# Eight completion rings instead of four for the DMAs of a transformer layer

## The chip, the cores and the metric

The kernel runs on the 8 cores of one Trainium2 chip. Each core takes one of the 8 batch entries of x (2048 tokens, 1024 channels) and the same weights; the cores exchange nothing. The metric is the device time of one execution in microseconds, that of the slowest core. A core has a matrix engine (PE, with its weight loads shown apart as PEld), VectorE (DVE), ScalarE (ACT), GpSimd (POOL) and SyncE (SP). SP and POOL issue the DMA transfers here.

## The reference

One post-norm layer: attention with learned relative positions (clipped at 32), a residual and a layer norm, then a feed-forward part with quantized activations and ternary weights, a depthwise convolution of width 3 along the tokens and a SiLU, again with residual and norm. Cut to what matters:

```python
def attn(x, Wq, Wk, Wv, Wo, b_o, rel_k_emb, rel_v_emb):   # 16 heads of 64
    Q, K, V = (x @ Wq.T), (x @ Wk.T), (x @ Wv.T)          # split into heads
    rel_idx = clip(pos[None, :] - pos[:, None], -32, 32) + 32
    scores = (Q K^T + einsum('bihd,ijd->bhij', Q, rel_k_emb[rel_idx])) / 8
    a = softmax(scores)
    ctx = a V + einsum('bhij,ijd->bihd', a, rel_v_emb[rel_idx])
    return ctx @ Wo.T + b_o

def ffn(x, w1, conv_w, conv_b, w2):                       # 1024 -> 4096 -> 1024
    h = bit_linear(x, w1)       # x rounded to 8 bits per token, w1 to -1, 0, 1
    h = silu(depthwise_conv1d(h, conv_w, conv_b))         # padding 1 and 1
    return bit_linear(h, w2)

x = layernorm(x + attn(x, ...))
x = layernorm(x + ffn(x, ...))
```

## The kernel before

**Stages.** The program loads and transposes x, converts the four attention weights to bf16 and transposes them through DRAM, and quantizes w1 and w2 and transposes them the same way. Attention follows, by pairs of heads: projections of one pair, then for each head a band near the diagonal and the main part by 16 blocks of keys. After attention (`post_attention`) the context is normalized and projected with Wo: four blocks of 512 tokens, in each eight chunks of the context (`ctxc`, two buffers in turn, one DMA each) times eight output blocks, so 64 matmuls a block of tokens, ahead of them eight matmuls with zeros, behind them eight VectorE instructions (L1074) that add the residual. Then come the first layer norm, the quantization of x, the feed-forward part, the second layer norm and the output.

**The feed-forward part** (`ffn`) takes 16 regions of 128 tokens. In each it first goes over the 32 chunks of 128 hidden channels. A chunk `hc` is eight matmuls with w1 (line 1274, shown in the profile as L311, since `mm` records them) into one of four banks of psA, bank `hc % 4`; three VectorE steps that apply the convolution's taps (L1295, L1301, L1317; in the first region L1285 with L1287 in place of the first, in the last one L1308 and L1313 in place of the third); the SiLU on ScalarE (L1322); and two VectorE steps that keep the running maximum of the absolute value (L1333, L1337; in chunk 0 only L1327). Then the scales of the region are worked out, and 32 chunks of w2 follow, each with a DMA of 256 KB into one of two buffers `w2Tc`, two VectorE steps (L1380, L1385) and eight matmuls. A store of the region to DRAM and a load of the next one end it.

**How the order is set.** Nothing is scheduled: the class `Builder` holds one list for each engine, and `emit` appends each instruction to the list of its engine in the order in which the Python code comes to it. An instruction has a list of waits, (semaphore, value) pairs that the instructions before it returned. PE, ACT and DVE have one semaphore each. The DMAs of SP and of GpSimd have `NRING` semaphores each (`sp0`, `sp1`, ... and `gp0`, `gp1`, ...), taken in turn; a DMA also waits for the DMA that used its semaphore before, so at most `NRING` transfers of a queue are under way. `build` leaves out a wait whose value this engine has waited for before.

**The relays.** `emit` first reduces the waits to one for each semaphore, in the order of their first appearance. When more than `FOLD_LIM` (7) are left, it takes the first seven away and puts a relay in their place:

```python
while len(waits) > self.FOLD_LIM:
    head, waits = waits[:self.FOLD_LIM], waits[self.FOLD_LIM:]
    waits = waits + [self._relay(head)]
```

A relay is a memset of two elements of `relay_buf` on VectorE (L286). It is appended to VectorE's list at this moment, waits there for the seven semaphores, and the instruction then waits for the relay. ScalarE's waits for PE always go through such a relay. The w1 matmuls wait for the eight loads of w1T (`tw1`), for the stage before (`dep`), for the chunk four back (`conv_done`) and for the last store of a region (`w2last`).

Of the kernel before, what the change touches and what calls it, by code (L numbers as in the profile page):

```python
# [14 lines left out]


class Builder:
    NRING = 4
    FOLD_LIM = 7

    def __init__(self):
# [23 lines left out]
    def emit(self, eng, waits, fn, inc=1):  # L45
# [14 lines left out]
        if eng in ("sp", "gp"):  # L60
            r = self.ring_idx[eng]
            self.ring_idx[eng] = (r + 1) % self.NRING
            sem = f"{eng}{r}"
# [12 lines left out]
    def dma_totals(self, eng):  # L76
        return [(f"{eng}{r}", self.val.get(f"{eng}{r}", 0))
                for r in range(self.NRING) if self.val.get(f"{eng}{r}", 0)]

# [21 lines left out]
class Prog:  # L101
# [1344 lines left out]
    def build_all(self, stage=9):  # L1446
# [33 lines left out]
        if stage >= 8:  # L1480
# [6 lines left out]
        names = ["pe", "act", "dve", "gpc"] + \  # L1487
            [f"sp{r}" for r in range(Builder.NRING)] + \
            [f"gp{r}" for r in range(Builder.NRING)]
        with ExitStack() as ctx:  # L1490
# [44 lines left out]
```

How the kernel before makes its waits and increments, by code:

```python
            def body(engine):  # L82
                waited = {}
                for waits, fn, inc, sem_name in self.q[eng_name]:
                    for (sname, sval) in waits:
                        if waited.get(sname, -1) < sval:
                            engine.wait_ge(sems[sname], sval)
                            waited[sname] = sval
                    inst = fn(engine)
                    if inc > 0:
                        assert inst is not None, f"{eng_name} step returned None"
                        inst.then_inc(sems[sem_name], inc)
```

## Time and profile before

| | us |
|---|---|
| median of 3 runs | 8160.69 (8155.07 to 8175.54) |
| the profiled execution | 8171.04 |
| its span on core 1, the slowest | 8169.3 |
| spans of the 8 cores | 8122.3 to 8169.3 |
| PE busy | 3157.3 (39%) |
| VectorE busy | 2449.9 (30%) |
| ScalarE busy | 818.0 (10%) |
| mean share of the DMA queue of SP | 15.4% |

Busy time is the time in which an engine executes instructions; registers, branches, semaphores and the issue of DMAs aren't counted. No engine is busy for half of the span. The page also follows the chain of work that ended last back from the last instruction: DMA 30% of the span, PE 29%, VectorE 22%, ScalarE 7%. The granted clock of PE, as a share of 2.4 GHz, is 0.60 in the mean on each core. Numbers in the trace are microseconds from the start of the span unless marked ns. In a row of a timeline the value in brackets is how long the engine sat idle before the row, with what ended the wait. Rows that show several like instructions in a row give their count behind x, and the busy time of all.

### The profile page before, as it was taken

What the parts mean: (1) busy time and instruction counts of PE and PEld (TensorE: products, weight loads), DVE (VectorE), ACT (ScalarE), POOL (GpSimd) and SP (SyncE); (2) the same over time, 40 slices, a digit from 0 to 9 for tenths busy, and PEclk for the clock granted to TensorE, in tenths of its full rate; (3) what the DMA queues carried; (4) which work ended last, traced back from release to release, by engine and by line L of the source; (5) the groups of instructions that cost most, each with busy time, mean ns of one, the idle gap of its engine ahead of it and who ended that gap; (6) DMA issues with size and microseconds to landing.
All of it is one profiled execution on the core that took longest, in us unless ns stands there. A gap on an engine that the chain in (4) does not pass through costs nothing.

```text
span 8169.3 us, 56908 instructions; the slowest of 8 cores (8122.3 to 8169.3 us)
## 1 busy us (share of the span) xinstructions
PE 3157.3 (39%) x16008; PEld 1666.8 (20%) x16008; DVE 2449.9 (30%) x7301; ACT 818.0 (10%) x1159; POOL 240.0 (3%) x375
## 2 busy tenths in 40 slices
PE   1000004544445454545454337134444444434443
PEld 1000001211212121212121112023333333333321
DVE  2044201111111111111111441735444544444434
ACT  0000002111111111111111001000000000000000
POOL 0000000000000000000000000000000000000000
PEclk9999995555555555555555558555555555555556
DMA  2563350000000000000000110131122122112221
GB/s 77 137 213 131 120 132 32 26 31 27 30 29 30 29 30 29 30 29 26 29 26 29 55 35 26 37 97 47 52 74 61 47 60 73 55 47 70 70 83 41
DMA packets 325521, 469.63 MB, mean 57 GB/s; under 512 B 157904, under 2 KB 205312, under 8 KB 315648
## 3 DMA queue, kind: packets, MB, share of 16 engines
q1 hardware_dynamic: 298960, 378.04, 15.4%
q0 software_dynamic: 26256, 87.96, 3.2%
q8 instruction: 138, 2.26, 0.1%
q14 instruction: 167, 1.37, 0.1%
HBM read 308.19 MB, written 132.51 MB: 54 GB/s over the span
## 4 chain that ended last, share of the span: by engine, by line
DMA 30%; PE 29%; DVE 22%; issue 10%; ACT 7%; DVEq 1%; SPq 1%; POOL 0%; ACTq 0%; POOLq 0%
PE psA L311 14%; PE psB L311 13%; DMA w2Tc<-stg_w2t 8%; ACT au L864 6%; DMA wstg<-w_in 3%; DMA wskew<-band_f 3%; DVE cbuf L1295 2%; DMA band_f<-fband 2%; DMA wbf<-stg_w 2%; DVE cbuf L1301 2%; DVE cbuf L1317 2%; PE psA L318 2%; DMA x_tm<-x_in 1%; DVE rstat L1012 1%; DVEq L87 1%
## 5 line engine op out<-in xcount | busy, mean ns | idle before, releaser
L311 PE MATMUL psA<-xbf,w1T 128*128 128x130 bf16 (+1 forms) x4096 | 504.2, 304 | 880.8 <-DVE cbuf L1317 574.5
L311 PE MATMUL psB<-au,v_tm 128*67 128x512 bf16 (+6 forms) x1280 | 485.8, 543 | 757.4 <-DVE au L883 757.4
L311 PE MATMUL psB<-xq2c,w2Tc 128*128 128x128 bf16 x4096 | 514.3, 306 | 481.0 <-DMA w2Tc<-stg_w2t 474.5
L864 ACT ACTIVATE au<-psA 128x2048 bf16<-128x2048 f32 x256 | 480.5, 1877 | 1434.7 <-DVE relay_buf L286 1434.7
L311 PEld LDWEIGHTS psA<-xbf,w1T 128*128 128x128 bf16 x4096 | 399.8, 138 | 986.5 <-issue 986.4
L311 PEld LDWEIGHTS psB<-xq2c,w2Tc 128*128 128x128 bf16 x4096 | 397.7, 138 | 607.8 <-issue 607.4
L286 DVE MEMSET relay_buf<- 1x2 f32 x677 | 40.6, 60 | 1426.4 <-PE psA L311 1274.9
L311 PEld LDWEIGHTS psB<-au,v_tm 128*67 128x67 bf16 x1280 | 177.5, 167 | 1073.3 <-issue 1066.8
L1322 ACT ACTIVATE h2reg<-cbuf 128x128 f32<-128x128 f32 x512 | 158.8, 310 | 2328.2 <-DVE cbuf L1317 2176.2
L1380 DVE TENSOR_TENSOR cbuf<-h2reg,psA 128x128 f32<-128x128 f32 x512 | 148.0, 289 | 645.9 <-PE psB L311 642.6
L311 PE MATMUL psA<-xbf,wqp 128*128 128x512 bf16 x256 | 74.3, 462 | 681.7 <-DMA wvp<-stg_vt 647.2
L318 PE MATMUL psA<-ident,au_band 128*128 128x128 bf16 x736 | 119.1, 296 | 534.3 <-DVE au_band L760 505.6
L311 PE MATMUL psA<-q_pair,klo 64*128 64x512 bf16 (+4 forms) x640 | 274.6, 551 | 0.0
L311 PE MATMUL psA<-q_pair,khi 64*128 64x512 bf16 (+4 forms) x640 | 257.3, 525 | 0.0
L1333 DVE TENSOR_TENSOR cbuf<-cbuf,h2reg 128x128 f32<-128x128 f32 x496 | 144.6, 292 | 256.0 <-ACT h2reg L1322 256.0
L1295 DVE TENSOR_SCALAR cbuf<-psA,cwc,cbc 128x128 f32<-128x128 f32 x480 | 194.5, 405 | 76.0 <-PE psA L311 76.0
L875 DVE TENSOR_TENSOR au<-au,mask_hi 128x128 bf16<-128x128 bf16 (+1 forms) x256 | 56.8, 222 | 533.1 <-ACT au L864 533.1
L1301 DVE SCALAR_TENSOR_TENSOR cbuf<-psA,cwc,cbuf 128x128 f32<-128x128 f32 x512 | 179.6, 351 | 56.3 <-DVE cbuf L1295 3.7
L776 DVE COPY abT<-psA 128x384 bf16<-128x384 bf16 (+1 forms) x256 | 89.3, 349 | 321.4 <-PE psA L318 321.4
L311 PE MATMUL psB<-abT,v_tm 128*65 128x128 bf16 x736 | 124.9, 304 | 155.8 <-DVE abT L776 155.8
L1317 DVE SCALAR_TENSOR_TENSOR cbuf<-psA,cwc,cbuf 128x128 f32<-128x128 f32 x480 | 168.0, 350 | 52.5 <-DVE cbuf L1301 3.2
L318 PEld LDWEIGHTS psA<-ident,au_band 128*128 128x128 bf16 x736 | 58.3, 117 | 615.0 <-issue 615.0
(208 smaller groups left out, 3509.8 us busy)
## 6 DMA issues: line engine op xcount, KB each, us to landing
w2Tc<-stg_w2t SPq DMA_DIRECT2D x512, 256.0 KB
wstg<-w_in SPq DMA_DIRECT2D x64, 1024.0 KB
band_f<-fband POOLq DMA_DIRECT2D x64, 384.0 KB, 2.9
auband_d<-au_band POOLq DMA_DIRECT2D x64, 384.0 KB, 2.6
wskew<-band_f POOLq DMA_DIRECT2D x48, 384.0 KB, 3.8
x_tm<-x_in SPq DMA_DIRECT2D x32, 512.0 KB
stg_w<-wbf SPq DMA_DIRECT2D x32, 512.0 KB
stg_w2t<-wbf SPq DMA_DIRECT2D x32, 256.0 KB
```

The lines of the kernel that those rows point to most:

```text
L87: engine.wait_ge(sems[sname], sval)
L311: lambda e: e.matmul(out, lhsT, rhs, start=start, stop=stop),
L318: lambda e: e.matmul(out, in_, idn[0:P, 0:P], start=start, stop=stop, is_transpose=True),
L776: ev = b.emit("dve", trs, lambda e, i=i, wd=wd: e.tensor_copy(self.abT[:, i * BAND_L: i * BAND_L + wd], self.psA[:, i * 512: i * 512 + wd ...
L864: lambda e, au0=au0: e.activation(self.au[:, au0:au0 + S], self.psA[:, 0:S], AF.Exp, scale=self.inv8))
L1012: trc = b.emit("dve", tg + [tprev], lambda e: e.reciprocal(self.rstat[0:2, :], self.rstat_raw[0:2, :]))
L1295: e.tensor_scalar(self.cbuf[:, c1s:c1s + RW], slot[:, o0 - 1:o0 - 1 + RW], self.cwc[:, hc * 3:hc * 3 + 1], self.cbc[:, hc:hc + 1], ALU.mul ...
L1301: c2s=c2s, o0=o0: e.scalar_tensor_tensor(self.cbuf[:, c2s:c2s + RW], slot[:, o0:o0 + RW], self.cwc[:, hc * 3 + 1:hc * 3 + 2], self.cbuf[:, ...
L1317: c2s=c2s, o0=o0: e.scalar_tensor_tensor(self.cbuf[:, c1s:c1s + RW], slot[:, o0 + 1:o0 + 1 + RW], self.cwc[:, hc * 3 + 2:hc * 3 + 3], self ...
L1322: tsil = b.emit("act", [tc_], lambda e, hc=hc, c1s=c1s: e.activation(self.h2reg[:, hc * RW:(hc + 1) * RW], self.cbuf[:, c1s:c1s + RW], AF. ...
L1333: e.tensor_tensor(self.cbuf[:, CB_H:CB_H + RW], self.cbuf[:, CB_H:CB_H + RW], self.h2reg[:, hc * RW:(hc + 1) * RW], ALU.max))
L1380: lambda e, hc=hc: e.tensor_mul(self.cbuf[:, CB_Q:CB_Q + RW], self.h2reg[:, hc * RW:(hc + 1) * RW], self.psA[0:128, 0:RW]))
```

## The change

`NRING` goes from 4 to 8. The names of the semaphores follow from it, eight `sp` and eight `gp`; the limit of the fold stays at seven.

```diff
 class Builder:
-    NRING = 4
+    NRING = 8
     FOLD_LIM = 7
```

The rings of all DMAs are dealt out anew by it, and so are the semaphores that stand in the lists of waits. The instructions of ACT, POOL and SP and their order are the same; those of PE are too, with other waits. VectorE's list gets more relays: 5127 where there were 677. Counted by the line that asks for them, 4096 of the new ones are for the w1 matmuls (one each), 256 for the matmuls of the output projection, 32 for its matmuls with zeros, 32 for its loads of `ctxc`, 32 for VectorE's evacuations of K, and 2 stand elsewhere.

VectorE's list in the first region of the feed-forward part, from the end of one chunk to the start of the next (L1333 and L1337 belong to the chunk before, L1285 and L1287 to the next):

```order
 L1333 TENSOR_TENSOR cbuf<-cbuf,h2reg 128x128
 L1337 SCALAR_TENSOR_TENSOR cbuf<-h2reg,cbuf 128x128
+L286 MEMSET relay_buf 1x2 x8
 L1285 TENSOR_SCALAR cbuf<-cbc 128x1
 L1287 TENSOR_SCALAR cbuf<-psA,cwc,cbc 128x127
```

Eight relays now stand between the last step of one chunk and the first of the next; the other instructions keep their order.

PE's list at the start of the feed-forward part, before (the first rows are the end of the quantization of x; the waits in brackets are those that are left after the repeated ones are dropped):

```order
L311 MATMUL psA<-srow,ones_r1f 128x512
L311 MATMUL psB<-arow,ones_r1f 128x512
L311 MATMUL psA<-xbf,w1T 128x129 [waits s_sp3,s_sp0,s_sp1,s_sp2,s_dve]
L311 MATMUL psA<-xbf,w1T 128x129 x31
L311 MATMUL psA<-xbf,w1T 128x129 [waits s_dve]
L311 MATMUL psA<-xbf,w1T 128x129 x7
```

and in the changed kernel:

```order
L311 MATMUL psA<-srow,ones_r1f 128x512
L311 MATMUL psB<-arow,ones_r1f 128x512
L311 MATMUL psA<-xbf,w1T 128x129 [waits s_sp2,s_dve]
L311 MATMUL psA<-xbf,w1T 128x129 [waits s_dve] x255
L318 MATMUL psA<-identf,cbuf 128x128 [waits s_dve]
L318 MATMUL psB<-identf,stat 2x128 [waits s_dve]
```

Before, the first four chunks (32 matmuls) stood behind one wait, and from the fifth on the first of eight waited for VectorE. Now each of the 256 matmuls of a region waits for VectorE, seven of the SP semaphores having gone into the relay.

VectorE's list in the output projection, from the last steps ahead of it to the residual of the second block of tokens:

```order
 L1031 TENSOR_TENSOR x_tm<-ctxc,psB 128x512
 L1035 TENSOR_TENSOR ctxc<-x_tm,psA 128x512
+L286 MEMSET relay_buf 1x2 x80
 L1074 SCALAR_TENSOR_TENSOR x_f<-psA,boc,x_f 128x512 x4
 L1074 SCALAR_TENSOR_TENSOR x_f<-psB,boc,x_f 128x512 x4
+L286 MEMSET relay_buf 1x2 x80
```

Ahead of each block's residual stand 80 relays: 8 for the matmuls with zeros, 8 for the loads and 64 for the matmuls, in the order of the code. Among those of the matmuls, six of the eight chunks have in their relays the semaphore of the load of `ctxc` that the chunk reads.

## Rows read from the trace of the kernel before

**Rows 1.** Page, costliest groups: instruction, count | busy us, mean ns | idle before, releaser

```profile
L311 PE MATMUL psA<-xbf,w1T 128*128 128x130 bf16 (+1 forms) x4096 | 504.2, 304 | 880.8 <-DVE cbuf L1317 574.5
```

**Rows 2.** Waits of 5340 to 7913 us: us in total, times, longest us

```profile
PE psA L311 <- DVE cbuf L1317: 574.5, 397, 2.2
PE psB L311 <- DMA w2Tc<-stg_w2t: 474.5, 465, 2.9
...
DVE cbuf L1295 <- PE psA L311: 76.0, 22, 5.5
...
SPq L87 <- PE psB L311: 2109.9, 480, 94.9
...
SPq L87 <- DMA x_d<-x_tm: 45.6, 15, 3.6
```

**Rows 3.** Timeline, one w1 chunk: start us, us, engine, instruction [idle before, releaser]

```profile
6002.53 0.41 DVE L1295 TENSOR_SCALAR cbuf<-psA,cwc,cbc 128x128 f32<-128x128 f32 x1
...
6003.94 0.31 ACT L1322 ACTIVATE h2reg<-cbuf 128x128 f32<-128x128 f32 x1 [2.12 <-DVE cbuf L1317]
6003.96 0.79 PEld L311 LDWEIGHTS psA<-xbf,w1T 128*128 128x128 bf16 x8 [1.65 <-issue]
6003.99 1.03 PE L311 MATMUL psA<-xbf,w1T 128*128 128x130 bf16 x8 [1.41 <-DVE cbuf L1317]
6004.35 0.29 DVE L1333 TENSOR_TENSOR cbuf<-cbuf,h2reg 128x128 f32<-128x128 f32 x1 [0.51 <-ACT h2reg L1322]
6004.76 0.29 DVE L1337 SCALAR_TENSOR_TENSOR cbuf<-h2reg,cbuf 128x128 f32<-128x128 f32 x1
6004.96 0.41 DVE L1295 TENSOR_SCALAR cbuf<-psA,cwc,cbc 128x128 f32<-128x128 f32 x1
```

**Rows 4.** All instructions on relay_buf: duration ns min/median/max, first and last start us

```profile
L286 DVE MEMSET relay_buf<- x677: 60/60/60, 1216.4 to 8168.9; 1x2 f32 x170
```

**Rows 5.** Timeline, second load of x, transposes behind relays

```profile
4500.55 0.29 DVE L446 COPY x_f<-psA 128x128 f32<-128x128 f32 x1 [0.72 <-PE psA L318]
4500.79 0.06 DVE L286 MEMSET relay_buf<- 1x2 f32 x1
...
4501.01 0.45 PE L318 MATMUL psA<-identf,x_tm 128*128 128x128 f32 x1 [0.57 <-DVE relay_buf L286]
```

**Rows 6.** Timelines, one block of the first region, and the second's start

```profile
5348.65 0.61 PE L311 MATMUL psA<-xbf,w1T 128*128 128x129 bf16 x8 [1.56 <-DVE cbuf L1317]
...
5505.67 1.89 PE L311 MATMUL psA<-xbf,w1T 128*128 128x130 bf16 x16 [10.26 <-DMA x_d<-x_tm]
...
5506.81 0.41 DVE L1295 TENSOR_SCALAR cbuf<-psA,cwc,cbc 128x128 f32<-128x128 f32 x1 [4.93 <-PE psA L311]
```

**Rows 7.** Timeline at the start, two small VectorE copies in a row

```profile
16.96 0.14 DVE L394 COPY rk64c<-rel 64x1 f32<-64x1 f32 x1
17.02 0.14 DVE L396 COPY rk0c<-rel 64x1 f32<-64x1 f32 x1
```

**Rows 8.** Windows: length, busy us (count) of PE, PEld, DVE, ACT, POOL, PEclk, DMA share, GB/s

```profile
4962.50:4989.50 27.00, 20.45 (x72) 7.40 (x72) 4.80 (x9) 0.00 (x0) 0.00 (x0) 0.81 0.13 39
...
5313.00:5343.00 30.00, 0.41 (x5) 0.44 (x6) 0.00 (x0) 0.00 (x0) 0.00 (x0) 0.50 0.91 301
...
6000.00:7000.00 1000.00, 419.48 (x3254) 320.82 (x3252) 468.20 (x1553) 64.19 (x207) 5.81 (x12) 0.51 0.20 57
```

**Rows 9.** Timeline of the output projection, PE

```profile
4949.50 1.02 PE L311 MATMUL psA<-ctxc,woT 128*128 128x512 bf16 x4 [0.35 <-DMA ctxc<-ctxn_d]
...
4950.36 1.03 PE L311 MATMUL psB<-ctxc,woT 128*128 128x512 bf16 x4
...
4953.82 1.02 PE L311 MATMUL psA<-ctxc,woT 128*128 128x512 bf16 x4 [0.42 <-DMA ctxc<-ctxn_d]
```

**Rows 10.** Waits of SP's queue, 0 to 150 us

```profile
SPq L87 <- DMA cwc<-cw_in: 3.2, 3, 2.7
SPq L87 <- DMA cbc<-cb_in: 3.2, 8, 0.7
```

## The prediction, made before the changed kernel was run

> **What bounds the kernel now.** I read the page first, then the waits of the feed-forward stretch, then its timeline, because the change alters only how waits are handed out. The page charges most of PE's idle time ahead of the w1 matmuls to VectorE [rows 1]. In the waits of 5340 to 7913 us [rows 2] PE waits 574.5 us in 397 places for VectorE's third convolution step, and 474.5 us in 465 places for the w2 chunk. SP's queue, in turn, waits 2109.9 us for PE and only 45.6 us for a transfer: it is held by buffers coming free, not by its ring. VectorE waits 76.0 us in only 22 places for the w1 matmuls, so in this stage it almost never waits for PE. The timeline shows why [rows 3]. A hidden chunk (128 of the 4096 hidden channels) is eight matmuls, three VectorE steps, one ScalarE step and two more VectorE steps. PE works four chunks ahead, in the four banks of psA, so its block (1.03 us) lies beside VectorE's steps. VectorE's own round, from one L1295 at 6002.53 to the next at 6004.96, sets the pace: **2.43 us a chunk**, 512 chunks.
>
> **What the change does.** With eight rings a list of tokens from SP's queue can name eight semaphores. `emit` folds a list of more than seven into a relay: a memset on VectorE, put at that point of VectorE's program, on which the instruction then waits. Relays go from 677 [rows 4] to 5127 by the order; 4096 of the 4450 new ones belong to the w1 matmuls, one for each. The semaphores in them were met long ago, but the relay stands behind everything that VectorE was given before it, and the last of that is L1337 of the chunk before. So PE can't run ahead at all: matmuls of chunk n start after chunk n-1 is wholly finished on VectorE. What was parallel becomes a ring.
>
> **The new round, step by step.**
> - First VectorE step of a chunk to the end of L1337: 6002.53 to 6004.76 + 0.29 = 6005.05, so 2.52 us [rows 3]. Nothing in it changes: the ScalarE step between is already waited for.
> - End of a VectorE step, through a relay, to the matmul behind it: the kernel before has this pattern where x is loaded again [rows 5]. The copy ends at 4500.55 + 0.29 = 4500.84, its relay at 4500.85, the matmul starts at 4501.01: 0.17 us.
> - Start of eight w1 matmuls to the first VectorE step that reads them: at the start of a region VectorE does wait for them, 5505.67 to 5506.81, 1.14 us [rows 6]. At the lower clock the block itself is 1.03.
> - Sum 2.52 + 0.17 + 1.14 = **3.83 us instead of 2.43, +1.40 a chunk**.
>
> The first chunk of each of the 16 regions is exposed before too, so 31 x 16 = 496 chunks pay: 496 x 1.40 = 694 us. The first chunk pays only for the relay hop, under 0.2 us x 16 = 3 us. The other seven relays of a chunk cost nothing extra: one memset takes 60 ns [rows 4], small VectorE instructions start 0.06 us apart even when each raises a semaphore [rows 7], so all eight are out after 0.5 us, while PE needs them 0.13 us apart for 1.03 us and VectorE would be waiting for PE anyhow. If their spacing were 0.13 us or more, they would begin to pace PE.
>
> Behind the new wait on PE nothing else is queued but the next matmuls; the queue that could be hurt through it, SP's w2 loads, waits for later matmuls and moves with them. The w2 stage itself has no folded list (its loads need four semaphores of SP and PE's), so its roughly two us a chunk stay.
>
> The page on VectorE of the Trainium skill (VectorE: DVE Perf Modes, section The DRAIN you can't avoid) says that an operation doesn't start until the one before has emptied the pipe. In the rows of the x load [rows 5] the relay starts at 4500.79, 0.05 us before the copy's end. By the page a relay would begin and end later by that much, 0.05 x 496 = 25 us more; the trace decides and the sum stays.
>
> **PE's clock.** The half level (1.2 GHz; granted 0.51 over 6000 to 7000 us [rows 8]) holds now with PE busy 0.42 of the time there. The new round leaves it busy 1.03 of 3.83, so I see no reason for it to rise. Right after a long run of matmuls one block took 0.61 instead of 1.03 [rows 6], which prices the other case.
>
> **The output projection.** Its 256 matmuls, its 32 zeroing matmuls and its 32 loads of ctxc get relays too, 80 for each of four column blocks. Now a chunk there takes (4953.82 - 4949.50) / 2 = 2.16 us, and a load comes 2.43 us after the block that freed its buffer (block end 4950.36 + 1.03 = 4951.39, next use 4953.82) [rows 9]. In the changed order, six of the eight relay groups of a column block wait on VectorE for the landing of the current chunk's load, and the relay of the next load stands behind them: the loads no longer overlap. A chunk then takes a whole load and two hops, about 2.4 + 0.4 = 2.8 us, + 0.64 x 32 = 20 us. Ends: 0 if two loads in flight gave nothing, 45 us if PE also falls to its lower clock (0.81 granted now [rows 8]), where eight matmuls of 512 columns would take some 3.4 us. I take 20, since the load row is the nearest.
>
> **Small terms.** 32 further relays ahead of the K evacuations, about 0.1 us each with the hop: 3 us. What the longer ring gives: SP's queue waited 3.2 + 3.2 us for its own tiny loads at the start [rows 10], which would go; -6 us. In the weight stages the buffers and not the ring hold SP, and the transposes wait for each other by token: 0. The w1T load has eight transfers in flight instead of four, but on engines already 0.91 busy [rows 8]: 0.
>
> **Sum.** The profiled execution took 8171.0 us; + 694 + 3 + 20 + 3 - 6 = 8885. The median of the runs is 10.3 us under the profiled execution, so 8875 us.
>
> **The term that rows don't show** is what it costs PE to have a wait on every matmul. Lowest: nothing, or slightly below if the block's modelled 1.14 is pessimistic. Highest by the rows: weight load and matmul no longer overlap, (0.79 + 1.03) instead of 1.03 for eight [rows 3], +0.78 x 496 = 387 us. I take nothing: seven of the eight relays are done well before PE gets to them. The page TensorE: Matmul & The Clock Gate of the Trainium skill (section Architectural detail: the array is 16× 32×32, not 1× 128×128) says that PE's queue can pull weight loads ahead of matmuls in flight. Eight loads busy for 0.79 us inside a block of 1.03 agree with that; by this rule the term is nothing so long as the waits are met, and no run here shows whether a wait on the load ends the pulling.
>
> **Rivals.**
> - *Waits break PE's overlap* (above): every chunk pays 0.78 us more. 8875 + 387 = 9262 us. It decides if a block of eight stretches from 1.03 towards 1.8 us. For it: 4096 new waits, never seen on such matmuls. Against: they are met. Chance 0.12.
> - *Relays only take VectorE's time*: if PE were in fact not held back (the relays passed before it asks), the cost is 8 x 0.06 = 0.48 us on VectorE's round, 512 x 0.48 = 246, so 8161 + 246 + 20 = 8427 us. Against: PE asks four chunks early, so the relay is always the late one. Chance 0.04.
> - *PE at full clock*: blocks of 0.61, 0.42 x 496 = 208 us back, 8667 us. Against: more idle time than now. Chance 0.03.
> - *Faster*: the loads of w2 are held by a ring of four and stream with eight. Place: the 474.5 us that PE waits for w2Tc; if all of it goes, 8161 - 475 = 7686 us. It would have to be that SP's issue waits for a transfer of its own; the waits show PE instead (480 of them) [rows 2], and that VectorE's relays don't bite. It decides from the point where the ring releases later than the matmuls of two chunks back. Chance 0.03.
> - *The change does nothing* (the folded waits are all met and cost no order): about 8155 us, chance 0.03.
>
> **How the numbers follow.** The forecast has 0.75. Its own range: 1.40 a chunk may be 1.2 to 1.65 (595 to 820 us) and the projection 0 to 45, so 8760 to 9020. A fifth may stay outside; most of what is left lies in the first rival, whose milder half (a few tens of ns a matmul) I take in: 8765 to 9100. A change under 0.3% (24 us) can't be told from none. Slower 0.94 (forecast and the first three rivals), same 0.03, faster 0.03.
>
> **What would show it.** In the changed profile VectorE's L1295 waits for PE in about 496 more places, 1.3 to 1.4 us each, near 680 us in total where it was 76; PE's w1 matmuls wait for relay_buf instead of L1317; relay_buf counts 5127 at 60 ns; chunks start 3.8 us apart; the granted clock stays near 0.5; the w2 stage keeps its waits; the ctxc loads of the projection stand one behind the other. If a block takes much over 1.05 us, the first rival is at work; if L1295 doesn't wait for PE, my whole reading of the order is wrong.

## The result: 10.0% slower

The changed kernel takes 8985.46 us (median of 8 runs, 8978.47 to 8990.25), the kernel before 8166.42 us beside it (8 runs, 8155.07 to 8175.54): the ratio is 1.1003, 95% interval 1.0991 to 1.1015, or +819 us. The forecast was 8875 us, 110 us less, in a range of 8765 to 9100. The ratios below all come with their 95% interval, against runs of the kernel before on the same chip.

The page of the changed kernel has these rows for the w1 matmuls and the relays (instruction, count | busy us, mean ns | idle before, releaser); the first answers to [rows 1]:

```profile
L311 PE MATMUL psA<-xbf,w1T 128*128 128x130 bf16 (+1 forms) x4096 | 612.1, 268 | 1660.6 <-DVE relay_buf L286 1525.8
...
L286 DVE MEMSET relay_buf<- 1x2 f32 x5127 | 150.1, 60 | 1618.4 <-PE psA L311 1273.5
```

PE's idle time before the w1 matmuls nearly doubled, from 880.8 to 1660.6 us, and what ends it has a new name: the relay, not L1317. The 5127 memsets themselves are busy for 150.1 us.

The waits of 5360 to 8730 us (us in total, times, longest us) answer to [rows 2]:

```profile
PE psA L311 <- DVE relay_buf L286: 1525.8, 508, 10.8
DVE cbuf L1295 <- PE psA L311: 660.3, 480, 5.1
...
PE psB L311 <- DMA w2Tc<-stg_w2t: 488.9, 455, 3.3
```

VectorE, which waited 76.0 us in 22 places for the w1 matmuls, now waits 660.3 us in 480: in every chunk of the 15 regions that have L1295 (in the first region L1285 stands in its place). PE's waits for w2Tc have hardly moved. One chunk in the timeline answers to [rows 3]:

```profile
6682.57 0.29 DVE L1337 SCALAR_TENSOR_TENSOR cbuf<-h2reg,cbuf 128x128 f32<-128x128 f32 x1
6682.80 0.17 DVE L286 MEMSET relay_buf<- 1x2 f32 x8
6683.00 1.02 PEld L311 LDWEIGHTS psA<-xbf,w1T 128*128 128x128 bf16 x8 [2.96 <-issue]
6683.03 1.19 PE L311 MATMUL psA<-xbf,w1T 128*128 128x130 bf16 x8 [2.80 <-DVE relay_buf L286]
6684.33 0.41 DVE L1295 TENSOR_SCALAR cbuf<-psA,cwc,cbc 128x128 f32<-128x128 f32 x1 [1.36 <-PE psA L311]
```

It reads as a ring. L1337 ends at 6682.86, the eight relays go out in 0.17 us, the matmuls start at 6683.03 (0.17 us later), and VectorE stands still until 6684.33. Before, it began the next L1295 at once. Over the whole trace of core 1 a chunk starts 4.02 us after the last one in the mean, where it was 2.46 (496 steps from one start to the next in each trace; the median is 3.99 where it was 2.43). The block of matmuls is longer too: 1.19 us where [rows 3] has 1.03.

### The profile page after: what moved, and what is told of

It reads as the page before. It is cut to its first block, busy times and chain, and to the rows that moved or that the text cites. A ratio compares the mean times of both kernels' runs of the same rounds, so it can differ in the third digit from the quotient of the medians.

```text
span 8983.7 us, 65711 instructions; the slowest of 8 cores (8945.8 to 8983.7 us)
## 1 busy us (share of the span) xinstructions
PE 3266.8 (36%) x16008; PEld 1695.5 (19%) x16008; DVE 2572.7 (29%) x11751; ACT 818.3 (9%) x1159; POOL 240.0 (3%) x375
## 3 DMA queue, kind: packets, MB, share of 16 engines
q8 instruction: 153, 2.51, 0.1%
## 4 chain that ended last, share of the span: by engine, by line
PE 29%; DMA 27%; DVE 25%; issue 9%; ACT 8%; DVEq 1%; SPq 1%; POOL 0%; ACTq 0%; POOLq 0%
PE psA L311 15%; PE psB L311 12%; DMA w2Tc<-stg_w2t 7%; ACT au L864 5%; DMA wstg<-w_in 3%; DMA wskew<-band_f 2%; DVE cbuf L1295 2%; DMA band_f<-fband 2%; DMA wbf<-stg_w 2%; DVE cbuf L1301 2%; DVE cbuf L1317 2%; ACT h2reg L1322 2%; PE psA L318 2%; DVE cbuf L1333 2%; DVE cbuf L1337 2%
## 5 line engine op out<-in xcount | busy, mean ns | idle before, releaser
L311 PE MATMUL psA<-xbf,w1T 128*128 128x130 bf16 (+1 forms) x4096 | 612.1, 268 | 1660.6 <-DVE relay_buf L286 1525.8
L311 PEld LDWEIGHTS psA<-xbf,w1T 128*128 128x128 bf16 x4096 | 425.7, 104 | 1849.5 <-issue 1755.0
L311 PE MATMUL psB<-xq2c,w2Tc 128*128 128x128 bf16 x4096 | 513.3, 307 | 495.4 <-DMA w2Tc<-stg_w2t 488.9
L286 DVE MEMSET relay_buf<- 1x2 f32 x5127 | 150.1, 60 | 1618.4 <-PE psA L311 1273.5
L1295 DVE TENSOR_SCALAR cbuf<-psA,cwc,cbc 128x128 f32<-128x128 f32 x480 | 196.7, 410 | 660.3 <-PE psA L311 660.3
L1333 DVE TENSOR_TENSOR cbuf<-cbuf,h2reg 128x128 f32<-128x128 f32 x496 | 144.6, 292 | 254.4 <-ACT h2reg L1322 254.4
L1317 DVE SCALAR_TENSOR_TENSOR cbuf<-psA,cwc,cbuf 128x128 f32<-128x128 f32 x480 | 168.0, 350 | 52.2 <-DVE cbuf L1301 2.8
L760 DVE TENSOR_TENSOR au_band<-au_band,wskew 128x1536 bf16<-128x1536 bf16 x64 | 61.3, 958 | 399.9 <-DMA wskew<-band_f 399.9
```

Source lines behind the costliest of these rows:

```text
L286: (lambda e, o=8 * k: e.memset(self.relay_buf[0:1, o:o + 2], 0.0))
L311: lambda e: e.matmul(out, lhsT, rhs, start=start, stop=stop),
L1295: e.tensor_scalar(self.cbuf[:, c1s:c1s + RW], slot[:, o0 - 1:o0 - 1 + RW], self.cwc[:, hc * 3:hc * 3 + 1], self.cbc[:, hc:hc + 1], ALU.mul ...
L1317: c2s=c2s, o0=o0: e.scalar_tensor_tensor(self.cbuf[:, c1s:c1s + RW], slot[:, o0 + 1:o0 + 1 + RW], self.cwc[:, hc * 3 + 2:hc * 3 + 3], self ...
L1333: e.tensor_tensor(self.cbuf[:, CB_H:CB_H + RW], self.cbuf[:, CB_H:CB_H + RW], self.h2reg[:, hc * RW:(hc + 1) * RW], ALU.max))
```

## The experiments

**No fold (e1).** Eight rings, and lists of up to fifteen semaphores:

```diff
-    FOLD_LIM = 7
+    FOLD_LIM = 15
```

> Eight rings, but the fold limit raised from 7 to 15, so that no list of waits is folded into a relay for its length (669 relays, against 5127 in the changed kernel and 677 before). Theory (the loss is the place of the relays in VectorE's order): the whole loss goes, w1 chunks start 2.45 us apart again, the time is within 0.3% of the kernel before (8142 to 8191 us), perhaps 6 us under it. Rival (the eight rings themselves cost time, through more transfers in flight or semaphores): a part of the 819 us stays. Also open: the changed kernel came to its output projection 19 us later than the kernel before; if the rings do that, this kernel is about 20 us (0.2%) slower.

Measured: 8164.03 us, ratio 0.998 (0.9971 to 0.9989), 14 us less than the kernel before (8177.93 us). The whole loss is gone, and 669 relays are left. So eight rings by themselves cost nothing; the loss comes from the fold that they set off. What the deeper ring gives is small, and where the 14 us arise is only partly seen: the mean chunk is 2.44 us instead of 2.46 (fewer stretched ones, 9 us in all).

**One wait a chunk (e2).** The changed kernel, with the waits on the first of eight matmuls alone:

```diff
-                                   tw1 + dep + [conv_done.get(hc - 4), w2last],
+                                   (tw1 + dep + [conv_done.get(hc - 4), w2last]
+                                    if kc == 0 else []),
```

> The changed kernel, but of the eight w1 matmuls of a chunk only the first has the list of waits, so one relay a chunk in place of eight, and no wait on the other seven. PE still can't start a chunk before VectorE has ended the one before. Theory: the wait of PE's queue ahead of each matmul is what made the way from the first matmul to VectorE's next step 1.30 us instead of the 1.14 that I had taken; without it 3.86 us a chunk instead of 4.02, 496 x 0.16 = 79 us, so about 8905 us. Rival 1: the seven extra relays on VectorE or the waits cost nothing and the time stays at 8985. Rival 2: most of the loss lies in the number of the waits and not in the order, then 8250 us.

Measured: 8915.16 us, ratio 1.09 (1.0885 to 1.0915), 70 us under the changed kernel. Each of the two was measured beside its own runs of the kernel before, so the ratios compare them better: 1.1003 - 1.09 of 8178 us is some 84 us. A chunk in the timeline of e2 (here VectorE's lines are one higher):

```profile
6683.87 0.29 DVE L1338 SCALAR_TENSOR_TENSOR cbuf<-h2reg,cbuf 128x128 f32<-128x128 f32 x1
6684.10 0.06 DVE L286 MEMSET relay_buf<- 1x2 f32 x1
6684.30 0.79 PEld L311 LDWEIGHTS psA<-xbf,w1T 128*128 128x128 bf16 x8 [3.05 <-issue]
6684.33 1.03 PE L311 MATMUL psA<-xbf,w1T 128*128 128x130 bf16 x8 [2.80 <-DVE relay_buf L286]
6685.47 0.41 DVE L1296 TENSOR_SCALAR cbuf<-psA,cwc,cbc 128x128 f32<-128x128 f32 x1 [1.31 <-PE psA L311]
```

From the first matmul to VectorE's step it is 1.14 us again, and the block is 1.03. So the ring alone makes a median chunk of 3.83 us (mean 3.85), and the other seven waits add the rest. The seven extra relays can't be what adds it: in the changed kernel all eight are out by 6682.97, before the first matmul at 6683.03, and from the last VectorE step to that matmul it is 0.17 us in both kernels. Where the waits sit is seen among the semaphore instructions of PE's queue, first in the changed kernel and then in e2 (count: duration ns min/median/max):

```profile
L87 PEldq EVENT_SEMAPHORE  x7334: 51/51/51, 15.9 to 8976.6; - x199
```

```profile
L87 PEldq EVENT_SEMAPHORE  x3750: 51/51/51, 15.8 to 8906.7; - x198
```

Each of these waits is an instruction of its own in PE's queue, 51 ns long, and e2 has 3584 fewer of them (512 x 7).

**Only the projection folded (e3).** One relay for the eight w1T loads, once, ahead of the regions:

```diff
+        tw1 = [b._relay(tw1)]
         resid_out = []
```

> The changed kernel, but the eight tokens of the w1T loads are put into one relay once, ahead of the first region, so that the w1 matmuls wait for that early relay and have lists short enough; the relays of the output projection stay. Theory: the feed-forward part is as before (2.45 us a chunk) and only the projection's 20 us and the small rest remain: 8185 to 8210 us. Rival (relays cost in attention or the weight stages too): over 8230 us.

Measured: 8200.86 us, ratio 1.0028 (1.0019 to 1.0038): +23 us over the kernel before, +37 over e1, which differs by the relays that are left (23 of the 37 in the projection). By the ratios (1.1003 against 1.0028), 97% of the loss was that of the w1 matmuls' relays, with the waits for them.

**The relays with four rings (e4).** The kernel before, with a relay for each w1 matmul:

```diff
-                                   tw1 + dep + [conv_done.get(hc - 4), w2last],
+                                   [b._relay(tw1)] + dep + [conv_done.get(hc - 4), w2last],
```

> The kernel before, with its four rings, but every w1 matmul is given a relay for the tokens of the w1T loads, at the same place as the fold puts it in the changed kernel. Theory: the relays alone make the loss of the feed-forward part, 496 x 1.56 = 775 us, the rings nothing: 8166 + 775 = about 8941 us (8925 to 8960). Rival (eight rings have a part in it): clearly less, under 8800 us.

Measured: 8959.70 us, ratio 1.0952 (1.0936 to 1.0969), +782 us; chunks start 4.02 us apart in the mean, as in the changed kernel. e1 and e4 together separate the two: the rings without the w1 relays give 0.998, the w1 relays without the rings 1.0952.

**The same memsets, awaited by nobody (e5).** The kernel before, with this ahead of each w1 matmul:

```diff
                 for kc in range(KC):
+                    b._relay([])
                     last = self.mm(slot,
```

> The kernel before with four rings, and the same 4096 memsets in the same places of VectorE's order, but they wait for nothing and PE doesn't wait for them. Theory: they cost VectorE its own time only; eight of them took 0.17 us in the changed kernel, so 512 x 0.17 to 0.20 = 87 to 100 us, ratio 1.011 to 1.013. Rival (relays only take VectorE's time, my case with 0.06 us each): 246 us, ratio 1.030; that rival would also have to explain the 782 us of the waited relays, which it can't. If they cost nothing at all, VectorE isn't the pace of a chunk.

Measured: 8272.50 us beside 8190.39, ratio 1.0101 (1.0086 to 1.0116), +82 us. A chunk in its timeline:

```profile
6031.82 0.29 DVE L1338 SCALAR_TENSOR_TENSOR cbuf<-h2reg,cbuf 128x128 f32<-128x128 f32 x1
6032.06 0.17 DVE L286 MEMSET relay_buf<- 1x2 f32 x8
6032.17 0.41 DVE L1296 TENSOR_SCALAR cbuf<-psA,cwc,cbc 128x128 f32<-128x128 f32 x1
...
6033.64 0.63 PE L311 MATMUL psA<-xbf,w1T 128*128 128x130 bf16 x8 [1.94 <-DVE cbuf L1318]
```

VectorE goes from L1338 at 6031.82 to the next L1296 at 6032.17, 0.35 us, where [rows 3] has 0.20 (6004.76 to 6004.96). The memsets cost their own time, 0.15 us a chunk, and no more. The 4096 memsets of e4, which PE waits for, cost 782 us.

**One chunk ahead (e6).** The changed kernel with all its relays and waits, but the code comes to the matmuls of chunk n+1 ahead of VectorE's steps of chunk n:

```diff
+            w1_chunk(0)
             for hc in range(HC):
+                if hc + 1 < HC:
+                    w1_chunk(hc + 1)
                 slot = self.psA[:, (hc % 4) * 512:(hc % 4) * 512 + EW]
-                last = None
-                for kc in range(KC):
...
+                last = mm_done[hc]
```

`w1_chunk` holds the same eight matmuls with the same waits, and keeps the token of the last one in `mm_done`.

> The changed kernel with all its 5127 relays and all the waits of its 4096 matmuls, but in the feed-forward part the code comes to the w1 matmuls of chunk n+1 before the VectorE steps of chunk n, so their relays stand one chunk earlier in VectorE's order. Theory (the place in the order makes the loss): PE is one chunk ahead again, VectorE sets the pace with 2.45 us and the eight memsets, about 2.63 us a chunk; 0.18 x 496 = 89, with the projection's 22 us about 8290 us where the kernel before takes 8178, ratio 1.013 to 1.016. Rival (the number of the waits and relays makes the loss): the time stays above 8800 us.

Measured: 8311.97 us beside 8190.39, ratio 1.0149 (1.0134 to 1.0164), +122 us. In its timeline:

```profile
5930.04 0.29 DVE L1345 SCALAR_TENSOR_TENSOR cbuf<-h2reg,cbuf 128x128 f32<-128x128 f32 x1
5930.27 0.17 DVE L286 MEMSET relay_buf<- 1x2 f32 x8
5930.39 0.41 DVE L1303 TENSOR_SCALAR cbuf<-psA,cwc,cbc 128x128 f32<-128x128 f32 x1
...
5930.50 1.18 PE L311 MATMUL psA<-xbf,w1T 128*128 128x130 bf16 x8 [1.40 <-DVE relay_buf L286]
```

The block takes 1.18 us as in the changed kernel, yet VectorE doesn't wait for it, since it is the block of the next chunk; chunks start 2.62 us apart. With the same number of relays and of matmuls that wait for them, nearly 700 us (1.1003 - 1.0149 of 8178 us) hang on the place of the relays alone.

**Four buffers for w2 (e7, e8).** The kernel before with `w2Tc` as four buffers in turn in place of two; e8 is the same on top of e1, with eight rings:

```diff
-        self.w2Tc = at("w2Tc", [128, 2 * D], BF16, alias=blk2)
+        self.w2Tc = at("w2Tc", [128, 4 * D], BF16, alias=blk2)
...
+                wp = hc % 4
-                tl = self.dma("sp", self.w2Tc[:, pp * D:(pp + 1) * D],
+                tl = self.dma("sp", self.w2Tc[:, wp * D:(wp + 1) * D],
-                              self.t_w2t + [w2cwar[pp]])
+                              self.t_w2t + [w2cwar[wp]])
```

> The kernel before with four rings, but four buffers for the w2 chunks in place of two. Theory: the loads of w2 are held by buffers coming free (the waits name PE), not by the ring, so up to four loads are under way and PE's 475 us of waiting for w2Tc mostly goes; what then bounds is the pair of xq2c buffers, about 1.2 to 1.4 us a chunk instead of 2.0, so 300 to 400 us less: 7780 to 7880 us. Rival (the ring or the bandwidth of the transfers holds the loads): less than 100 us is gained.

> The same four w2 buffers with eight rings and the fold limit at 15. Theory: with four buffers there are never more than four loads of w2 under way, the ring of eight adds only what it gave without them (0.2%, about 14 us): within 20 us of the kernel with four rings and four buffers. Rival (a deep ring lets w2's loads stream): over 50 us faster than it.

Measured: e7 7771.04 us, ratio 0.9484 (0.9468 to 0.9500), and e8 7760.55 us, ratio 0.9473 (0.9459 to 0.9487), beside 8190.39. PE's wait for w2Tc in e7, and what SP's queue waits for (window of 5340 to 7500 us):

```profile
PE psB L311 <- DMA w2Tc<-stg_w2t: 126.3, 172, 2.3
```

```profile
SPq L87 <- PE psB L311: 1653.5, 432, 89.9
```

PE's wait falls from 474.5 to 126.3 us, and the w2 stage (start of its first matmul to start of its last, mean of all regions and cores) from 61.9 to 35.7 us a region. The gain of 419 us was a little more than the 300 to 400 that I expected. It was the two buffers that held these loads. Eight rings beside four bring another 10 us, which the two overlapping intervals can't tell from none. Both beat the kernel before and the changed one; e8 is the fastest I ran.

## Why the prediction was right, and by how much it was off

*What bounds the kernel, and what the change does.* Right. The relays are 5127, PE's waits for w2Tc stayed (488.9 us where they were 474.5), and the chunk became a ring. e1, e4 and e6 show that it is the place of the relay in VectorE's order: rings alone, nothing lost; relays alone, the loss of the feed-forward part; relays one chunk earlier, most of it gone.

*2.52 us inside VectorE's round, 0.17 us through the relay.* Both held within 0.01 us: 6680.35 (L1295) to 6682.86 is 2.51, and from L1337's end to the matmul it is 0.17. Over all chunks the medians are 2.52 and 0.17:

```profile
6680.35 0.41 DVE L1295 TENSOR_SCALAR cbuf<-psA,cwc,cbc 128x128 f32<-128x128 f32 x1 [1.35 <-PE psA L311]
```

The relay starts at 6682.80, 0.06 us before the end of the step ahead of it, as in [rows 5]. The rule that I quoted from the Trainium skill (VectorE: DVE Perf Modes, The DRAIN you can't avoid) has an exception in the same section, which I left out: a next operation that isn't held starts earlier. The relay's start is in line with the exception and not with the 25 us that I worked out from the bare rule.

*1.14 us from the matmuls to VectorE.* This is the term that was mis-sized: 1.30 us (6683.03 to 6684.33; 1.29 in the median), because of the price of a wait on every matmul, for which I took nothing within bounds of 0 and 0.78 us. e2 gives it: 1.14 without the seven extra waits. In the changed kernel the seven later matmuls of a block, too, have a semaphore instruction of 51 ns ahead of their weight load in PE's queue. The weight loads then no longer start together with the matmul before. In the trace before they start 0.002 us after it, in the changed one 0.095 us (6683.193 to 6683.288). Matmuls start 0.126 us apart instead of 0.108, and the second one 0.126 instead of 0.063 behind the first (medians of core 1). 496 x 0.16 = 79 us. The first rival was thus half right: a waiting load isn't pulled ahead. It costs a fifth of the price that I gave it, since load and matmul still overlap in part. The page TensorE: Matmul & The Clock Gate of the Trainium skill (section Architectural detail: the array is 16× 32×32, not 1× 128×128) says that the queue can pull loads ahead; what the prediction left open behind it is answered by these rows: a met wait does cost something here.

*The sum.* Feed-forward: 496 x (4.02 - 2.46) = 774 us where I had 694, so the 79 us of that term are nearly all of the difference. I had taken the usual chunk (2.43) for the mean one (2.46). The changed kernel has some longer chunks as well (usual 3.99, mean 4.02), so this drops out of the difference, which was luck. The first chunks and the turns of a region add 5 us more (3 forecast). The rest of the 110 us lies mostly ahead of the feed-forward part, in what follows.

*The output projection.* 23 us (from the last reciprocal of the normalization to the first square of the layer norm 188 us instead of 165, median of the cores), forecast 20. The timeline of core 1 shows the loads one behind the other:

```profile
4967.59 0.87 DVE L286 MEMSET relay_buf<- 1x2 f32 x9 [2.44 <-DMA ctxc<-ctxn_d]
4967.80 1.02 PE L311 MATMUL psA<-ctxc,woT 128*128 128x512 bf16 x4 [1.76 <-DVE relay_buf L286]
...
4970.98 2.58 DVE L286 MEMSET relay_buf<- 1x2 f32 x26 [2.51 <-DMA ctxc<-ctxn_d]
4971.18 1.02 PE L311 MATMUL psA<-ctxc,woT 128*128 128x512 bf16 x4 [1.50 <-DVE relay_buf L286]
```

This chunk takes 3.38 us (4967.80 to 4971.18) where I had worked out 2.8. VectorE waits 2.51 of them for the load, which is near the 2.4 that I took; the nine relays ahead of the next load take 0.87, where I had 0.4 for two hops. The other value was too low as well: over all four blocks of core 1 chunks start 2.48 us apart before, not the 2.16 of [rows 9], and 3.25 in the changed kernel. The difference is 0.77 where I had 0.64, so the nearly right total rests on two errors that cancel, which is luck.

*Small terms.* The changed kernel came to the second load of x 19 us later than the kernel before in the profiled executions (median of the cores), where I had 3 for the K evacuations and -6 for the ring. e4, e5 and e7, which have the four rings and the instructions of the kernel before up to there, came 9, 30 and 15 us later than it too, so single executions differ by as much in these stages, and neither the rings nor the relays are needed for it. What the two small terms measure isn't settled.

*The clock.* As forecast it didn't rise: 0.50 over the feed-forward part, in this window of the changed kernel (length, busy us and count of PE, PEld, DVE, ACT, POOL, PEclk, DMA share, GB/s), [rows 8] before:

```profile
5364.00:8720.00 3356.00, 1184.82 (x8344) 850.85 (x8344) 1286.74 (x8080) 160.16 (x513) 15.51 (x32) 0.50 0.16 46
```

*The other rivals.* That relays only take VectorE's time is excluded by e5 (82 us, where the case had 246 for all): eight memsets come some 0.016 us apart in the mean, not 0.06. That the ring held w2's loads is excluded by e1, e7 and e8.

## What to carry to other kernels

A wait that is folded into an instruction on another engine inherits all that stands ahead of it in that engine's order, even when what it waits for was met long ago. When a number of semaphores or queues changes, count the instructions that a builder adds by its own rules, and see behind what they land. And wait once for a group of instructions of one engine: what is in order needs no second wait, and on PE each further one had its price.

## What the runs showed of the hardware

- A met wait on a matmul of 130 columns costs PE 18 ns in spacing at the lower clock (0.126 us instead of 0.108), and about 0.16 us for a block of eight, where the seven waits are instructions of 51 ns in PE's queue.
- Eight memsets of two elements, without waits, are done on VectorE in 0.17 us, though each is shown with 60 ns, and delay the next step by 0.15 us (e5). In the projection nine take 0.87 us, 0.10 us from one to the next: there each has a semaphore instruction of its own ahead of it, for the relay eight places back.
- In e5 two blocks of w1 matmuls, soon after a region's start, ran at the full clock (granted 1.00 from 6031.0 to 6034.3 us), 0.63 us each instead of 1.03, and the chunk was not shorter by it (2.58 us from 6032.17 to the next start at 6034.75, the median of the whole run). VectorE set the pace there, and PE's faster clock gave nothing.
